# How often the matmuls of a running maximum are issued: a fixed repeat in four chunks, or a count worked out from shapes

### What is the reference?

```
attn = einsum(q, k) / sqrt(16) + slopes * (arange(T) - 511)
masked = where(causal, attn, finfo(float32).min)
probs = softmax(masked)
out = einsum(probs, v)
```

### What does the change do?

The fixed repeat (two issues of each unit while chunks 0 to 3 are scored, else one) is replaced by a count. For each half step, `half_time` adds up an assumed TensorE time in ns from the widths of the scores, the masks and the product. The difference to 1160 ns for each planned unit plus 50 is shared out in portions of 215 ns, and each unit is issued that often, at least once.

```diff
-WARMING = 4
...
+            def half_time(n, b, half, before):
+                def first(m, j):
+                    return max(0, j - TPC * (m % NCH)) * P
+
+                time = 110 + (CH - first(n, b)) * 5 // 12 + (110 if b >= TPC * (n % NCH) else 0)
+                q0, q1 = max(first(*before), half * CH // 2), (half + 1) * CH // 2
+                return time + (250 + (q1 - q0) * 16 // 9 if q0 < q1 else 0)
...
-                        for _ in PLAN.get(2 * (step0(n) + b) + half, ()):
-                            max_unit(n_max, i_max, 2 if n < WARMING else 1)
+                        units = PLAN.get(2 * (step0(n) + b) + half, ())
+                        spare = len(units) * 1160 + 50 - half_time(n, b, half, before or (n, b))
+                        for _ in units:
+                            max_unit(n_max, i_max, max(1, spare // (len(units) * 215)))
```

### What does the profiler show before the change?

One profiled execution on the slowest core, in us unless ns is written; L12 is line 12 of the kernel. 1 busy time (PEld: TensorE's weight loads), 2 busy tenths in 40 slices (PEclk: granted clock), 3 DMA queues, 4 the chain that ended last, 5 costly groups with the idle time before them and its releaser, 6 DMA issues. The chain is left out here.

```text
span 2361.6 us, 47506 instructions
## 1 busy us (share of the span) xinstructions
PE 2167.1 (92%) x18258; PEld 1071.7 (45%) x18259; DVE 1628.2 (69%) x2499; ACT 1395.5 (59%) x2757; POOL 200.5 (8%) x262
## 2 busy tenths in 40 slices
PE   8789999999999999999999999999979399999980
PEld 5454444344334334443334344433458266666650
DVE  5367899979678797889988889888048333333336
ACT  3315677778468787878878877877955211111115
POOL 1000000000000000000000000000006411111110
PEclk9878999989689899999989999998987599999995
DMA  7623212224322223321111310000054211111116
GB/s 260 232 75 109 67 59 76 59 68 122 92 67 67 67 67 80 84 77 49 49 40 41 87 42 14 11 7 1 7 167 137 76 42 49 45 45 45 45 40 213
DMA packets 145013, 175.85 MB, mean 74 GB/s; under 512 B 29632, under 2 KB 106960, under 8 KB 144816
## 3 DMA queue, kind: packets, MB, share of 16 engines
q1 hardware_dynamic: 134848, 152.30, 21.5%
q0 software_dynamic: 9984, 20.99, 2.8%
HBM read 81.99 MB, written 92.27 MB: 74 GB/s over the span
## 5 line engine op out<-in xcount | busy, mean ns | idle before, releaser
L721 DVE TENSOR_REDUCE a_part_max<-a_mx_ps 128x2 f32<-128x1024 f32 (+3 forms) x1152 | 1276.8, 1133 | 246.2 <-PE a_mx_ps L587 144.7
L706 ACT ACTIVATE a_p<-a_st_ps 128x512 f32<-128x512 f32 (+3 forms) x2232 | 1137.8, 564 | 418.9 <-PE a_st_ps L634 197.1
L655 PE MATMUL a_ot_ps<-a_p,a_v 128*32 128x256 f32 (+1 forms) x8704 | 708.6, 401 | 24.5 <-ACT a_o L696 24.5
L634 PE MATMUL a_st_ps<-a_q,a_k 52*128 52x512 f32 (+1 forms) x2260 | 577.4, 489 | 3.1 <-ACT a_p L706 2.9
L608 PE MATMUL a_mx_ps<-a_k,a_q 52*128 52x512 f32 (+3 forms) x2664 | 537.5, 416 | 38.7 <-POOL a_v L515 21.9
L634 PEld LDWEIGHTS a_st_ps<-a_q,a_k 52*128 52x128 f32 x2260 | 232.3, 190 | 459.7 <-ACT a_p L706 432.4
L655 PEld LDWEIGHTS a_ot_ps<-a_p,a_v 128*32 128x32 f32 x8704 | 177.8, 110 | 352.5 <-issue 189.9
L608 PEld LDWEIGHTS a_mx_ps<-a_k,a_q 52*128 52x128 f32 x2664 | 268.8, 199 | 75.3 <-DVE a_part_max L721 45.2
L1315 ACT ACTIVATE e_act_gate<-e_gate_ps 128x512 f32<-128x512 f32 x71 | 42.4, 597 | 338.8 <-PE e_gate_ps L1259 338.8
L1346 DVE TENSOR_TENSOR e_hidden<-e_up_ps,e_act_gate 128x512 f32<-128x512 f32 x71 | 49.1, 691 | 184.9 <-PE e_up_ps L1259 184.9
L519 POOL DMA_DIRECT2D maxima<-a_max_turned x32 | 23.6, 739 | 1370.7 <-DVE a_max_turned L738 1333.0
(11 more groups left out here) (139 smaller groups left out, 1193.1 us busy)
## 6 DMA issues: line engine op xcount, KB each, us to landing
table_x<-a_zeros SPq DMA_DIRECT2D x37, 1032.0 KB, 6.3
w<-L_ffn_W SPq DMA_DIRECT2D x24, 512.0 KB, 4.0
e_xs<-table_x SPq DMA_DIRECT2D x71, 129.0 KB, 2.3
q_parts<-p_parts SPq DMA_DIRECT2D x16, 512.0 KB, 3.6
k_parts<-p_parts SPq DMA_DIRECT2D x16, 512.0 KB, 3.1
a_q<-q_parts SPq DMA_DIRECT2D x64, 128.0 KB
a_k<-k_parts SPq DMA_DIRECT2D x64, 128.0 KB
o_heads<-a_o SPq DMA_DIRECT2D x32, 256.0 KB, 4.7
```

The costliest lines, as they stand in the source:

```text
L634: last = nc.tensor.matmul(bank[:, q0:CH], k_sb[rows, hp, k0:k0 + P].bitcast(F32R), q_sb[n % SLOTS_Q][rows, hp, q0:CH].bitcast(F32R), start ...
L655: last = nc.tensor.matmul(ot_ps[32 * h:32 * h + 32, q0:q1], v_sb[:, b, VW * h:VW * h + 32], probs[s % SLOTS_P][:, h, q0:q1], start=(b == 0 ...
L706: nc.scalar.activation(probs[s % SLOTS_P][:, h, q0:CH], scores_bank(s * HPG + h)[:, q0:CH], ACT.Exp).then_inc(probs_ready, 1)
L721: nc.vector.tensor_reduce(part_max[:, :, hp, j, kc], mx_ps[m % 2][:, :, 0:width], AX.X, ALU.max).then_inc(max_reduced, 1)
```

### What were the times without the change?

| | before |
|---|---|
| time, median of 3 | 2346.39 us (2343.15 to 2347.06) |
| the profiled execution: its own time, its span | 2363.46 us, 2361.6 us |
| busy, share of the span: TensorE, VectorE, ScalarE | 92%, 69%, 59% |
| mean granted TensorE clock over the span | 0.925 |

### Did it help?

Run time went down by 1.2%.

| | before | after |
|---|---|---|
| time, median of 4 | 2344.77 us (2335.73 to 2347.06) | 2315.97 us (2311.82 to 2319.53) |
| ratio, with its 95% interval | | 0.988 (0.985 to 0.992) |
| profiled execution: time, span | 2363.46, 2361.6 us | 2311.82, 2310.0 us |
| mean granted clock over the span | 0.925 | 0.960 |
| at clock 0.50, from 198 us to the last reduction | 150 us in 8 stretches | none |

The kernel is 29 us, 1.2%, faster. The profiled execution of before took longer than each of the four timed ones, so the two profiles lie 52 us apart and overstate the gain; what they show is its kind. The time at clock 0.50 in the last row, and in what follows, is summed from windows of 6 us, each counted as 12 us times (1 - granted clock). It comes from one profiled execution of each kernel. A drop is a stretch at clock 0.50.

What follows compares the result with a forecast made beforehand. TensorE and VectorE were taken to bound attention almost together. Repeats +11 us, first chunks about -6 us (together +5) and saved clock drops -17 us gave -12 us against 2346: 2334 us, range 2306 to 2360 us.

Steps and rivals of the forecast that it cites:

- The step that was too small: Chunk ends in attention: denser TensorE work saves a third of the roughly 50 us cost of clock 0.50, -17 us.
- The terms that cost: Chunk ends: repeats in the last step delay scores feeding exponentials ahead of the copy, 0.4 us on 28 chunks, +11 us.
- The term with the wrong sign: First four chunks: dropping the second issue from single-unit half steps gives back about 6 us.
- The way to the other side: Chunk ends: copy wait stays, drops as frequent, added issues delay the chain; about 2354 us, chance of slower 0.32.

Runs made afterwards that it cites:

- the repeats of the second step: Against the kernel with one issue per unit from chunk 7 on: four issues in the first half of each chunk's second step from there; 2312.2 us, ratio 0.985.

### Why the kernel became faster, and where the prediction was too small

**The main cause.** TensorE's clock fell to half at chunk ends, and the repeats around those ends stopped it. In the profile before, attention spent 150 us at 0.50 between 198 us and its last reduction, in eight stretches, and each began within 1 us of the end of TensorE's wait for ScalarE's copy of the finished product; in the profile after it spent none. With the new rule left in the first seven chunks, and every unit issued once from the eighth on, the kernel took 2346.0 us, as before (ratio 0.999, interval 0.996 to 1.002). With nothing but the chunk ends changed, from the fifth chunk on, it took 2314.3 us, the full gain (ratio 0.986, interval 0.979 to 0.993).

**What at the chunk end does it.** The repeats in the next chunk's first half step. With these alone behind the first seven chunks the kernel took 2311.1 us, with no drops. With those in the last step alone, as many matmuls about 2.5 us earlier, it took 2329.8 us, with 58 us at half clock. The two kernels have the same 3034 recorded matmuls of the maximum, so the amount of work added is not the cause. The first half step's repeats fill gaps in which TensorE waits for exponentials and shorten the wait for the copy: it falls from 20.5 to 14.8 us in 24 chunk ends. The last step's repeats take away TensorE's other waits, for reductions and exponentials (6.8 us in all), but leave 19.4 us of the wait for the copy, and all five drops that remain begin within 1 us of the end of one. That it is TensorE's idling, and that added work is not needed as such, shows in the run whose repeats at the ends were all gone and whose copy was moved one exponential ahead. The copy wait fell to 3.5 us, the time at half clock from 82 to 20 us, and the kernel took 2296.4 us, faster than the change under study. Four issues right ahead of the wait, filling most of it, gave 2312.2 us.

The copy wait is the main one at which the clock fell, but not the only one. In the kernel with one issue of each unit from the eighth chunk on, three of six drops in one profile began 3 to 4 us before the end of the copy wait, behind waits for a DMA (1.33 us) or for reductions (0.3 to 0.5 us, two in a row). The few short drops that were left when the copy wait was moved or filled began behind such waits too, all at chunk ends.

The Trainium skill, "TensorE: Matmul & The Clock Gate", section "What's actually happening", says that the clock gate is set by how busy TensorE has been recently, and that its window is free-running. The first half agrees with the eight drops here, each at a wait of 0.8 to 0.94 us. The second would fit that only some ends fell, and others in each kernel: eight in the kernel before from 198 us on, and six, four of them at other ends, in the kernel without the chunk-end repeats. No run here tests it.

**The step that was too small.** The prediction put 50 us of cost on the clock drops and let the change save some of it ("I take a third, -17 us"). In the profiled executions it saved them all. The mechanism and the place were named rightly (drops that start at chunk ends, denser work there); the share was a guess with no row behind it. The cost was rightly sized, though the time at half clock behind 500 us was put at some 120 us and is 140: 54 us for these 140. The microseconds around one drop in the profile before show what row was missing: the clock falls out of the copy wait (TensorE 0.18 us busy in the last 1 us at full clock), and the change's repeats lie just ahead of it. Between the profiles the intervals with drops gave back 54 us, and the repeats cost 3 us from 504 us on and 2 us before; that is the 49 us by which the last maxima come sooner. The profiled execution of before was a long one. Between the medians the whole change gave 28.8 us where 12 were predicted.

**The terms that cost.** Each of 28 chunks was to cost 0.4 us, 11 us in all. Over the sixteen intervals from one chunk's maxima to the next that ran at full clock in both profiles, it is 0.2 us in the mean: 0.3 to 0.6 us in seven of them, and next to nothing in nine. At one end, the last step's scores lie 2.42 us ahead of the next chunk's in place of 2.06, and the next half step grew by 0.11 us (1.84 to 1.95), which was to vanish and nearly did. The extra pairs of matmuls, put at 108 before and some 380 after, are 108 and 362.

**The term with the wrong sign.** The first chunks were to give back 6 us, as half steps with one unit lose their second issue. When the fifth chunk's maxima are stored, at 290 us, the kernel after is indeed 4 us ahead. Between there and 413 us it then loses 6 us, where half steps with two units went from one issue to three, a cost that the sum left out; with one issue left in them, the second of the two intervals took 66.2 us in place of 69.8. Over the first group of heads the kernel after ends up 2 us behind. Old rule or new rule there, the time is the same within the runs' spread (2314.3 us with the old, 2316.0 us with the new).

**The way to the other side**, a slower kernel, was that the wait for the copy stays and the drops come as often. The wait did stay, 0.60 us in place of 0.94, and the drops went.

**What stays open.** Whether the clock follows the longest wait or the sum of work around it. Moving the copy left the most TensorE work in the 6 us at a chunk end (5.59 us), and still kept three short drops, while 5.40 us with repeated matmuls kept none. The kind of matmul may count, and no run separates that. The time at half clock was read in one execution of each kernel, so differences of 10 or 20 us in it are not shown to be lasting. No run put the moved copy and the repeats together. The drops in the early start-up, before 198 us, and those behind attention were not studied.

### What carries over to other kernels?

Where the granted clock falls in a kernel whose TensorE is 92% busy, look at windows of 1 us before each fall, and find the wait that ends there: here waits of up to 0.94 us, at every chunk's end, came to 20.5 us in 24 ends, and the change, which put work around them, gained 29 us, mainly through the clock. Remove such a wait first; moving one copy by one exponential took 17 us of waiting away and gained 50 us over the kernel without fillers (repeated matmuls that only keep TensorE busy) at the ends. The best placed filler gained 35 us over it. If it can't be removed, put the filler directly ahead of it or where TensorE waits for something else, and check with the same amount of filler in another place that it is the place that helps.

### What did the runs show of the hardware?

In the kernel before, waits of 0.8 to 0.94 us, in a TensorE otherwise nearly full, were followed by stretches of 10 to 51 us at clock 0.50, in which TensorE was busy nearly all the time (50.45 of 51.20 us in the longest). Not every such wait was: of 24 chunk ends from 504 to 1652 us, seven fell. In other kernels here the clock also fell behind two waits of 0.2 to 0.3 us that ended 1.1 us apart (at 964 and 1325 us with the copy moved, at 877 and 1390 us with the repeats of the second step). In a stretch at 0.50 the kernel lost 0.39 us for each microsecond (54 us for 140).

Of 19 executions the kernel before ran 18 in 2327 to 2358 us and one in 2371 us, while the kernel with the repeats of the first half step alone, whose drops in attention were gone, ran from 2310.0 to 2312.9 us over four. Spans and granted clocks go together (2325.7 us at 0.942, 2356.2 us at 0.927). By these two, an estimated 74 us more at clock 0.50 went with 30.5 us more time, or 0.41 us for each, close to the 0.39 from the intervals. So much of what looks like noise in such a kernel is the clock.
